# Perceiver block: attention output stage one tile later, inputs copied out by VectorE, third and fourth transposed groups side by side

## What was changed

- The output stage (division, projection with Wo, residual) of a tile runs two tiles behind the scores and not one; the projection goes to the last quarter of bank 7.
- Input transposes go to bank 5, and VectorE copies them to aT.
- Group 2 of the probabilities is transposed behind the next tile's scores, beside group 3; both go through bank 4, and ScalarE copies both.
- On TensorE q and k come before v, and the input transposes lie between the two halves of the values.

```diff
--- before.py
+++ after.py
@@ -423,18 +423,13 @@
             step[0] += 1
             act.wait_ge(s["act_step"], step[0])
 
-            def evac_inputs(t, u):
-
-                act.wait_ge(s["tr_done"], t + 1)
-                if t >= 2:
-                    act.wait_ge(s["v_done"], t - 1)
-                a.copy(aT[:, u, :], banks[4][:, 0:3 * P]).then_inc(s["a_evac"], 1)
-
             def evac_qk(t, u):
                 act.wait_ge(s["qk_done"], t + 1)
                 if t >= 2:
 
                     act.wait_ge(s["qm_ready"], t - 1)
+                    if t >= 4:
+                        act.wait_ge(s["x_updated"], t - 3)
                     for r in range(4):
                         act.wait_ge(scored[r], t - 1)
                 a.activation(qT[:, u, :], banks[7][:, 0:P], ACT.Identity, bias=bqc[:, 0:1],
@@ -453,30 +448,27 @@
                                         ACT.Exp, bias=nmax[:, r, k:k + 1], scale=1.0)
                 last.then_inc(s["exp_done"], 1)
 
-            def evac_pt3(t):
-                act.wait_ge(s["pt_done"], 4 * t + 4)
+            def evac_pt(t, r):
+                act.wait_ge(s["pt_done"], 4 * t + r + 1)
                 if t >= 1:
                     act.wait_ge(s["od_done"], t)
-                a.copy(ppT[:, 3, :], banks[4][:, :]).then_inc(s["pt_evac_act"], 1)
+                a.copy(ppT[:, r, :], banks[4][:, :]).then_inc(s["pt_evac_act"], 1)
 
             def tile(t, u, first, last):
-                if t + 1 < NT and not first:
+                if not last and not first:
                     evac_qk(t + 1, 1 - u)
-                if t + 2 < NT and not first:
-                    evac_inputs(t + 2, u)
                 if not first:
-                    evac_pt3(t - 1)
+                    evac_pt(t - 1, 2)
+                    evac_pt(t - 1, 3)
                 for r in range(4):
                     exp_scores(t, r, first)
 
-            evac_inputs(0, 0)
             evac_qk(0, 0)
-            evac_inputs(1, 1)
             evac_qk(1, 1)
-            evac_inputs(2, 0)
             std_of(2, slice(FIRST, NT))
             each_tile(tile)
-            evac_pt3(NT - 1)
+            evac_pt(NT - 1, 2)
+            evac_pt(NT - 1, 3)
 
             def evac_tiles():
 
@@ -553,29 +545,32 @@
 
                 pe.wait_ge(s["xln_ready"], t + 1)
                 pe.wait_ge(ctx_loaded[u], (t - u) * 8 + 16)
-                if t < 3:
-                    if t >= 1:
-                        pe.wait_ge(s["a_evac"], t)
-                else:
-                    pe.wait_ge(s["pt_evac_dve"], 3 * (t - 3) + 1)
-                nc.tensor.transpose(banks[4][:, 0:P], xln[:, u, :], ident[:])
-                nc.tensor.transpose(banks[4][:, P:2 * P], cx[:, u, 0, :], ident[:])
-                nc.tensor.transpose(banks[4][:, 2 * P:3 * P], cx[:, u, 1, :], ident[:]) \
+                if t == 1:
+                    pe.wait_ge(s["a_evac"], 1)
+                elif t >= 2:
+                    pe.wait_ge(s["v_evac"], t - 1)
+                nc.tensor.transpose(banks[5][:, 0:P], xln[:, u, :], ident[:])
+                nc.tensor.transpose(banks[5][:, P:2 * P], cx[:, u, 0, :], ident[:])
+                nc.tensor.transpose(banks[5][:, 2 * P:3 * P], cx[:, u, 1, :], ident[:]) \
                     .then_inc(s["tr_done"], 1)
 
             def project_qk(t, u):
                 pe.wait_ge(s["a_evac"], t + 1)
                 if t >= 1:
                     pe.wait_ge(s["qk_evac"], t)
+                if t >= 5:
+                    pe.wait_ge(s["x_updated"], t - 4)
                 mm(banks[7][:, 0:P], wq[:], aT[:, u, 0:P], start=True, stop=True)
                 mm(banks[7][:, P:3 * P], wk[:], aT[:, u, P:3 * P], start=True, stop=True) \
                     .then_inc(s["qk_done"], 1)
 
             def project_v(t, u):
-                if t >= 2:
-                    pe.wait_ge(s["pt_evac_dve"], 3 * (t - 1))
+                if t == 0:
+                    pe.wait_ge(s["a_evac"], 2)
                 elif t == 1:
-                    pe.wait_ge(s["v_evac"], 1)
+                    pe.wait_ge(s["a_evac"], 3)
+                else:
+                    pe.wait_ge(s["pt_evac_dve"], 2 * (t - 1))
                 for b in range(BT):
                     last = mm(banks[5][:, b * D:(b + 1) * D], aT[:, u, (1 + b) * P:(2 + b) * P], wv[:],
                               start=True, stop=True)
@@ -606,61 +601,70 @@
 
                 pe.wait_ge(s["exp_done"], 4 * t + r + 1)
                 if r == 3:
-                    pe.wait_ge(s["a_evac"], NT if t + 3 >= NT else t + 4)
-                elif r == 0 and (t >= 1):
-                    pe.wait_ge(s["pt_evac_act"], t)
+                    pe.wait_ge(s["pt_evac_act"], 2 * t + 1)
+                elif r == 0 and t >= 1:
+                    pe.wait_ge(s["pt_evac_act"], 2 * t)
                 elif r == 1:
-                    pe.wait_ge(s["v_evac"], NT if t + 1 >= NT else t + 2)
+                    if t + 3 < NT:
+                        pe.wait_ge(s["a_evac"], t + 4)
+                    else:
+                        pe.wait_ge(s["v_evac"], min(t + 2, NT))
                 elif r == 2:
-                    pe.wait_ge(s["pt_evac_dve"], 3 * t + 2)
-                bank = banks[4] if r in (0, 3) else banks[5]
+                    pe.wait_ge(s["pt_evac_dve"], 2 * t + 1)
+                bank = banks[5] if r == 1 else banks[4]
                 for k in range(4):
                     last = nc.tensor.transpose(bank[:, k * P:(k + 1) * P], pp[:, r, k * P:(k + 1) * P],
                                                ident[:])
                 last.then_inc(s["pt_done"], 1)
 
-            def values(t, u):
-
-
-                pe.wait_ge(s["pt_evac_dve"], 3 * t + 3)
-                pe.wait_ge(s["pt_evac_act"], t + 1)
-                pe.wait_ge(s["v_evac"], t + 1)
+            def values(t, u, which):
+
+
+                if which == 0:
+                    pe.wait_ge(s["pt_evac_dve"], 2 * t + 2)
+                    pe.wait_ge(s["pt_evac_act"], 2 * t + 2)
+                    pe.wait_ge(s["v_evac"], t + 1)
+                    if t >= 1:
+                        pe.wait_ge(s["attn_ready"], t)
+                for b in range(BT):
+                    for j in range(4):
+                        at = (2 * b + j // 2) * P + (j % 2) * S
+                        for r in range(4):
+                            lhsT = vm[:, t % 3, b * 4 + r, 32 * j:32 * j + 32] if which == 0 else head_ones[:, j, :]
+                            c = which * P + b * S
+                            last = mm(banks[6][32 * r:32 * r + 32, c:c + S], lhsT, ppT[:, r, at:at + S],
+                                      start=(which == 0 and b == 0 and j == 0),
+                                      stop=(which == 1 and b == 1 and j == 3))
+                if which == 1:
+                    last.then_inc(s["od_done"], 1)
+
+            def project_out(t, u):
+                pe.wait_ge(s["attn_ready"], t + 1)
                 if t >= 1:
                     pe.wait_ge(s["x_updated"], t)
-                for which in range(2):
-                    for b in range(BT):
-                        for j in range(4):
-                            at = (2 * b + j // 2) * P + (j % 2) * S
-                            for r in range(4):
-                                lhsT = vm[:, t % 3, b * 4 + r, 32 * j:32 * j + 32] if which == 0 else head_ones[:, j, :]
-                                c = which * P + b * S
-                                last = mm(banks[6][32 * r:32 * r + 32, c:c + S], lhsT, ppT[:, r, at:at + S],
-                                          start=(which == 0 and b == 0 and j == 0),
-                                          stop=(which == 1 and b == 1 and j == 3))
-                last.then_inc(s["od_done"], 1)
-
-            def project_out(t, u):
-                pe.wait_ge(s["attn_ready"], t + 1)
-                mm(banks[6][:, 2 * P:3 * P], attnT[:, u, :], wo[:], start=True, stop=True) \
+                pe.wait_ge(s["qk_evac"], min(t + 4, NT))
+                mm(banks[7][:, 3 * P:4 * P], attnT[:, u, :], wo[:], start=True, stop=True) \
                     .then_inc(s["wo_done"], 1)
 
             def tile(t, u, first, last):
                 scores(t, u, first)
                 if not first:
+                    transpose_probs(t - 1, 2)
                     transpose_probs(t - 1, 3)
+                if t + 2 < NT:
+                    project_qk(t + 2, u)
                 if not last:
                     project_v(t + 1, 1 - u)
-                if t + 2 < NT:
-                    project_qk(t + 2, u)
+                if t >= 2:
+                    project_out(t - 2, u)
                 if not first:
-                    values(t - 1, 1 - u)
-                transpose_probs(t, 0)
-                transpose_probs(t, 1)
+                    values(t - 1, 1 - u, 0)
                 if t + 3 < NT:
                     transposes_in(t + 3, 1 - u)
                 if not first:
```

(42 more changed lines are left out.)

## What the kernel has to compute

```python
def _L0_xattn_ref(query, key, value, mask, Wq, bq, Wk, bk, Wv, bv, Wo, bo):
    q = (query @ Wq + bq).reshape(b, -1, H, HD).transpose(0, 2, 1, 3)
    k = (key @ Wk + bk).reshape(b, -1, H, HD).transpose(0, 2, 1, 3)
    v = (value @ Wv + bv).reshape(b, -1, H, HD).transpose(0, 2, 1, 3)
    scores = jnp.einsum('bhsd,bhtd->bhst', q, k) / sqrt(HD)
    scores = jnp.where(keep, scores, neg)
    w = jax.nn.softmax(scores, axis=-1)
    w = jnp.where(keep, w, 0)
    out = jnp.einsum('bhst,bhtd->bhsd', w, v).transpose(0, 2, 1, 3).reshape(b, -1, D)
    return out @ Wo + bo

x = x + _L0_xattn_ref(_layernorm(x), ctx, ctx, mask, ...)   # the part that is changed
x = x + _L0_attn_ref(_layernorm(x), ...)                    # scan over 64 steps
x = x + _L0_ffn_ref(x, routers, W1, W2)                     # 4 layers, 16 experts
```

## Where the time went without the edit

| | before |
|---|---|
| time, median of 3 (lowest to highest) | 614.9 us (609.98 to 617.53) |
| profiled execution: its time / its span | 620.82 us / 619.1 us |
| TensorE busy (matmul) | 496.2 us, 80% |
| VectorE busy | 333.5 us, 54% |
| ScalarE busy | 274.6 us, 44% |
| GpSimd busy | 197.0 us, 32% |
| mean granted TensorE clock | 0.942 |
| reciprocals of the first and last tile start at | 35.9 us and 190.4 us |

### Its profile

The page is one execution under the profiler, slowest core; times in us unless marked ns, Lnnn a source line. Parts: engine busy times, 40 slices in busy tenths (PEclk is TensorE's granted clock), DMA queues, the critical chain, the costliest instruction groups (busy, mean ns, idle before and its releaser), DMA issues.

```text
span 619.1 us, 16857 instructions
## 1 busy us (share of the span) xinstructions
PE 496.2 (80%) x5788; PEld 403.8 (65%) x5788; DVE 333.5 (54%) x746; ACT 274.6 (44%) x684; POOL 197.0 (32%) x243
## 2 busy tenths in 40 slices
PE   2586868686777877799976799977799987599894
PEld 1365656575554633799943799943599963399792
DVE  3466666665664769345528445527544534744442
ACT  1455555565455430565510466620366621166440
POOL 7233131312001114433532532531541550541343
PEclk9799999998988987999999799997799997899988
DMA  5100000049200020110120110030110112010005
GB/s 134 32 17 19 12 20 12 18 150 328 81 3 2 1 68 8 35 28 19 37 85 1 39 32 15 36 94 0 31 34 9 40 42 58 22 31 19 24 31 152
DMA packets 30690, 28.11 MB, mean 45 GB/s; under 512 B 4624, under 2 KB 24464, under 8 KB 30608
## 3 DMA queue, kind: packets, MB, share of 16 engines
q1 hardware_dynamic: 26512, 18.62, 10.3%
q0 software_dynamic: 4096, 8.40, 4.4%
HBM read 20.71 MB, written 6.29 MB: 44 GB/s over the span
## 4 chain that ended last, share of the span: by engine, by line
PE 56%; DVE 18%; issue 8%; DMA 6%; ACT 4%; POOL 4%; another core or an unknown queue 1%; SPq 1%; DVEq 0%; POOLq 0%; ACTq 0%
PE bank L787 17%; PE bank L800 16%; PE bank L637 5%; DVE ppT L896 3%; PE bank L618 3%; PE bank L599 3%; DMA cur<-token_rows 3%; DVE rden L902 3%; DVE ohr L1065 2%; PE bank L593 2%; DMA ppT<-token_rows,token_i 1%; DMA token_rows<-ysort,token_i 1%; POOL token_rows L390 1%; PE bank L776 1%
## 5 line engine op out<-in xcount | busy, mean ns | idle before, releaser
L1114 DVE SCALAR_TENSOR_TENSOR pp<-pp,bank 128x512 f32<-128x512 f32 x124 | 85.4, 688 | 129.7 <-ACT pp L539 127.0
L800 PE MATMUL bank<-w,pp 128*128 x992 | 137.2, 282 | 12.7 <-DVE pp L1114 10.6
L787 PE MATMUL bank<-vm,ppT 128*128 x992 | 138.3, 285 | 0.0
L800 PEld LDWEIGHTS bank<-w,pp 128*128 128x128 f32 x992 | 123.1, 195 | 15.8 <-issue 15.3
L787 PEld LDWEIGHTS bank<-vm,ppT 128*128 128x128 f32 x992 | 126.2, 199 | 1.3 <-issue 0.2
L539 ACT ACTIVATE pp<-bank 128x512 f32<-128x512 f32 x124 | 74.2, 598 | 101.0 <-PE bank L787 87.6
L530 ACT COPY ppT<-w 128x512 f32 x124 | 75.9, 612 | 60.9 <-DVE piece_tile L1087 60.2
L390 POOL DMA_INDIRECT token_rows<-ysort,token_i x64 | 62.3, 974 | 108.1 <-DVE ysort L1124 93.0
L383 POOL DMA_INDIRECT ppT<-token_rows,token_i x64 | 61.8, 966 | 64.5 <-PE bank L776 38.4
L683 PE MATMUL bank<-trib,onesb 128*128 128x512 bf16 x308 | 78.3, 412 | 0.0
L452 ACT ACTIVATE pp<-bank,nmax 128x128 f32<-128x128 f32 x256 | 68.0, 426 | 1.9 <-DVE nmax L889 1.9
(11 more groups left out here) (182 smaller groups left out, 540.6 us busy)
## 6 DMA issues: line engine op xcount, KB each, us to landing
w<-in_L_ffn_W_dram SPq DMA_DIRECT2D x1, 4096.0 KB, 14.8
cur<-token_rows SPq DMA_DIRECT2D x16, 256.0 KB, 4.0
cx<-in_ctx_dram SPq DMA_DIRECT2D x16, 128.0 KB, 2.1
token_rows<-cur SPq DMA_DIRECT2D x1, 1024.0 KB, 5.1
ppT<-token_rows,token_i POOLq DMA_INDIRECT x64
token_rows<-ysort,token_i POOLq DMA_INDIRECT x64
out_dram<-xs SPq DMA_DIRECT2D x4, 256.0 KB, 2.7
xs<-in_x_dram SPq DMA_DIRECT2D x1, 768.0 KB, 5.7
```

The costliest lines, as they stand in the source:

```text
L787: last = mm(banks[2 + j % 2][:, c * P:(c + 1) * P], w1_piece[:, j % 2, c * P:(c + 1) * P], xT[:, ds(tile_of[j] * P, P)], start=True, stop= ...
L800: last = mm(banks[6 + j % 2][:, 0:D], hh[:, j % 2, c * P:(c + 1) * P], w2[:, ds(e * FF + c * P, P)], start=(c == 0), stop=(c == FC - 1))
L1114: v.scalar_tensor_tensor(hh[:, j % 2, :], th[:, j % 2, :], 1.0, banks[2 + j % 2][:, :], ALU.add, ALU.mult).then_inc(s["h_ready"], 1)
```

## A guess before measuring

It took a loop through several engines, none full, to set the 10.25 us tile, falling to about 8.7. Savings of 18.6 and about 1, less about 2 for the drain, net 17.5 us: 597 us, 590 to 605 in 8 of 10.

## Timing with the edit

Faster: a run takes 3.7% less time than it did.

The changed kernel took 590.65 us, the median of 4 runs (588.04 to 594.89); the kernel before, run beside it, 613.91 us (609.98 to 617.53). The ratio is 0.963, 95% interval 0.954 to 0.972: faster.

A forecast was written before the change was run, and what follows sets the result against it.

The forecast's parts named there:

- The loop: Attention stage before the change: scores through transposes, values, reciprocal, copies, output matmul and residual to next scores sets 10.25 us.
- a loop through ScalarE: Attention tile after the change: scores, third and fourth groups with their copies through one bank, exponentials; 8.7 us.
- Its first term: Start of the loop through ScalarE: from the mask matmul to the end of the scores, 1.64 us.
- the handover of 0.14 us: In the loop through ScalarE: fourth group follows the third group's copy because both use one bank; 0.14 us, an estimate.
- the 0.1 back to the next scores: End of the loop through ScalarE: from the exponentials to the next scores, 0.1 us, an estimate.
- TensorE's own length: Attention tile after the change: TensorE alone needs 7.65 us plus some 0.9 idle between the two groups, 8.5.
- Twelve tiles: Attention stage: period falls from 10.25 to about 8.7, 1.55 us on each of twelve tiles, 18.6 us saved.
- the last three: Last three attention tiles, which load no inputs: gain about 1 us in all.
- the drain: End of the attention: one more output stage and two copies in series on ScalarE cost about 2 us.
- The term of the tiles: Attention stage: the saving of 1.55 us a tile, 18.6 us on twelve tiles.
- The rival: Attention: low TensorE clock takes its 7.65 us past 10, kernel about 618 us; no own chance, within 2% 0.16, slower 0.04.

## Review

### Why the prediction held

**The loop.** The prediction said that no engine was full, and that a tile of 10.25 us was set by a loop from scores through values, reciprocal, copy, output matmul and residual back to the next scores. Shown: with the output stage alone moved one tile later, the tile fell to 8.17 us and the kernel to 580.2 us, from 613.2 (the median of 13 runs; 608.5 without the seven longest); with everything changed but the output stage, the tile was 9.59 us and the kernel took 604.3. This is the main cause of the measured outcome: the output stage has left the loop, which is worth 1.00 us of a tile in the changed kernel (9.59 to 8.59) and 2.08 us (10.25 to 8.17) where nothing else is changed.

**What remains.** It then said that a loop through ScalarE, with two copies through one bank and the exponentials, would set 8.7 us. Measured: 8.59. Its first term, 1.64 us from the mask matmul, runs to the start of the transposes behind the scores, not to the end of the scores, and is 1.64 in the changed kernel too. Projecting q and k inside TensorE's wait between the two groups left the tile at 8.61 us and the kernel at 590.7, and moved TensorE's idle time to the exponentials, 0.56 us: the loop named was the right one. Two of its terms were estimates without a row: the handover of 0.14 us between the third group's copy and the fourth group's transposes is 0.15 in the trace of the changed kernel (55.85 to 56.00), and the 0.1 back to the next scores is 0.14 (61.39 to 61.53). The 0.1 us too much lies between the second copy and the exponentials, which start 0.48 us after the copy's start, not 0.59. TensorE's own length, put at 8.5, is 7.81 busy and 0.77 waiting, the same as the tile.

**What the other parts are worth.** The prediction credited the change as a whole. The runs separate it: input copies on VectorE, the third group beside the fourth and TensorE's new order save together 0.66 us of a tile while the output stage is still in the loop, and cost 0.42 (8.17 to 8.59) once it is out. By the loop just named, the likely reason is the third group's copy, which then stands in ScalarE's loop; which of the parts costs how much was not run apart. The kernel was 10 us faster without them (580.2 for 590.65), and its last reciprocal started at 164.4 us for 177.9 and 177.0.

**The sum.** Twelve tiles were to save 18.6 us, the last three 1, and the drain to cost 2: net 17.5 (the terms add up to 17.6). The medians differ by 23.3, with an interval of the ratio that allows 17.5 to 28. In two traces of each kernel the attention differs by 15.6 us (193.0 to 177.4, means). The term of the tiles came out a little small: in the kernel before's trace at full clock, ten tiles take 14.8 us more than the mean of the changed kernel's two, where 15.5 were forecast, because in each trace two or three of the ten tiles are longer than 8.6 us. The other trace of the kernel before lost 4.0 us more to the low clock, which no term held, and with it the ten tiles save 16.8.

Two steps failed. The first is the drain, put at 2 us lost: from the last mask matmul to the last reciprocal the stage took 15.0 us before and 14.3 after (means of two traces each). The kernel before ran that tile's mask and scores at the low clock, 2.98 us for 1.64, so that without it the drain costs some 0.6 us (an estimate from these figures), not 2. The second is the start, which had no term: 2.7 us lost. VectorE's copy of the third tile's inputs stands ahead of twelve tiles' statistics, the first maximum comes 1.4 us later, and TensorE runs most of the second tile at the low clock (12.1 us, granted clock 0.62; 11.6 and 0.65 in the second trace). In the kernel with only the output stage moved that start doesn't occur, but it differs in more than the copy, so the copy as the cause is read from the rows and not shown by itself.

**What stays open.** Some 6 of the 21.5 us between the mean spans lie behind the attention, in code that the change doesn't touch. That part took 428.7 and 414.3 us in two traces of the kernel before, 415.2 and 415.9 in the changed one, and 409.6 to 411.3 in the four variants. Of the 14.4 us between the first two, 8.5 are three waits of ScalarE for something that the profile can't name, and 3.7 the two "issue" stretches ahead of two of them; they stand in that one trace alone, so they are no property of the kernel, and what they waited for stays open. Putting the layers' code elsewhere by 17 instructions of TensorE moved nothing that could be measured (ratio 1.003, interval 0.991 to 1.014). The attention varies too: in that run, whose attention is the old one, the last reciprocal started at 202.3 us. With it as a third trace the old attention is at 196.1 us in the mean, 18.7 above the changed one, and less is left for the rest. The profiled executions also came from more than one chip: the three with 409.6 to 410.3 us ran on one, those with 414.3, 415.9 and 411.3 on another, and one kernel's trace on both was not taken.

The measured 590.65 us is at the edge of the range, 590 to 605. The mechanism was forecast; that the median came 6 us lower than 597 was not, and rests, as far as the traces show, on parts that the sum didn't hold: the old attention's low clock, and the layers, which differ between executions. That it still fell inside the range is in part luck.

**The rival.** A low clock in the new order would have brought the kernel to 618 us. In the changed kernel it came for the second tile and in parts of the end of the stage (granted 0.93 from the thirteenth mask matmul on, for 0.89 before); in ten tiles of the middle the granted clock was 1.00 in both traces.

### What to carry to other kernels

Where several engines are all well below full and one tile repeats to the hundredth of a microsecond, follow the loop in the chain of waits, and move out of it what only produces a result that nobody in the loop needs: here one tile of delay for the output stage gave 28 to 33 us by itself (580.2 us for 613.2, the median of 13 runs, or for 608.5 without the seven longest). Then price the other parts of the same change against the loop that is left, not against the old one, since they can turn from a gain to a cost. The Trainium skill, "Perfetto Trace Analysis", section "Optimization Strategies", advises to optimise the engines that keep the matmul engine waiting; here no engine had to get faster, only the order had to change: TensorE was busy for 7.65 us of a tile before and 7.65 in the best variant, while the tile went from 10.25 to 8.17. And look at the start: a copy given to an engine that works in order holds up all that stands behind it.

### What the runs showed of the hardware that was not expected

TensorE stands still in straight code with nothing to wait for that the profile shows, which the profile calls issue. From the first tile on, the longest such gap of the attention stage falls in the stretch where the feed-forward weights are loaded (slices in which 212 to 346 GB/s were moved), in all eight traces: it was 2.40 us in the first trace of the kernel before and 2.04 in that of the kernel after, and between 2.10 and 4.89 us in the other six. From the chain, the kernel before and the kernel after:

```profile
148.42 2.40 issue
```

```profile
142.65 2.04 issue
```

No run took the weight load away, so that the load causes the gap was not shown.

The attention and the part behind it differed between two executions of one kernel by 5 and 14 us (190.4 and 195.6 us, 428.7 and 414.3), so one profiled execution of each is too little to say in which stage a difference of 6 us lies.
